# Evictions on ScalarE and elementwise work on GpSimd in a fused attention and expert layer

## The diff under test

In the main loop VectorE keeps the maxima, the low part of the maxima, the value times gate and the reciprocal. ScalarE evicts q and k (with the bias added), v, and y in two halves, each to SBUF; it evicts the gate's PSUM tile twice, as tanh and as a copy. GpSimd multiplies q and k by the rotary factors and forms all three parts, forms tanh times gate plus gate, weights y, normalises the attention output, and adds the biases to its projection. The bias of v is carried through Wout into the output bias. In the first phase the layer norm goes to GpSimd, and x reaches the output by one DRAM-to-DRAM transfer. The probabilities have three sets of buffers instead of two, their product with v comes two steps later instead of one, y is two tasks, some loops are unrolled, and the order of some DMA issues on SyncE changes.

```diff
-TASK_AT = {... 7: "value0", 9: "o", 10: "gate1", 11: "value1", 12: "c1", 14: "y"}
+TASK_AT = {... 7: "value0", 9: "gate1", 10: "value1", 11: "o", 12: "c1", 13: "y0", 14: "y1"}
# SyncE
-                sp.dma_start(out_rows[bass.ds(b * S, S), :].rearrange("(t p) d -> p t d", p=P), xb[:, par]
-                             ).then_inc(xb_out[par], DMA)
...
             store_parts(0)
+            sp.dma_start(out_rows, rows).then_inc(out_in, DMA)
...
-                if b + 2 < B:
-                    store_parts(b + 2)
-                if b > 0:
-                    store_rden(b - 1, 1 - par)
                 move_cmax(2 * b + 1, TASK_NO[b, "c0"])
                 store_oT(b, par, 0)
                 if b > 0:
+                    store_rden(b - 1, 1 - par)
                     spread_rden(b - 1, 1 - par)
                 if b + 2 < B:
+                    store_parts(b + 2)
                     fill_stacks(b + 2)
# TensorE
-                        if j == 2 and step:
-                            times_v((step - 1) // 16, (step - 1) % 16 // 4, (step - 1) % 4)
+                        if j == 1 and step >= 2:
+                            times_v((step - 2) // 16, (step - 2) % 16 // 4, (step - 2) % 4)
# ScalarE
-                nc.scalar.copy(split[:, n, 1, :], rest[:, n]).then_inc(middle_done, 1)
+                nc.scalar.activation(raw[:, n], misc, ACT.Identity, bias=bqk[:, n:n + 1]).then_inc(misc_free, 1)
...
+                nc.scalar.copy(v_ones[:, par, :, :, 0:HD], misc.rearrange("p (k h d) -> p k h d", k=KB, h=HEADS)
+                               ).then_inc(misc_free, 1)
...
                 elif name[0] == "g":
                     act.wait_ge(misc_done, no + 1)
-                    nc.scalar.activation(th[:], misc, ACT.Tanh, scale=0.5).then_inc(th_made, 1)
+                    after(act, gated_made, 2 * b + int(name[-1]))
+                    nc.scalar.activation(th[:], misc, ACT.Tanh, scale=0.5)
+                    nc.scalar.copy(gate[:], misc).then_inc(misc_free, 1)
+                elif name[0] == "y":
...
+                    nc.scalar.copy(y_raw[:, t:t + 2, :].rearrange("p t d -> p (t d)"), misc[:, t * P:(t + 2) * P]
+                                   ).then_inc(misc_free, 1)
# VectorE: scale_and_rotate, save_v, normalise, layer_norm and the eviction of y go; of the gate:
-                    nc.vector.scalar_tensor_tensor(gated[:], th[:], 1.0, misc, ALU.add, ALU.mult
-                                                   ).then_inc(misc_free, 1)
                 elif name[:-1] == "value":
                     dve.wait_ge(misc_done, no + 1)
+                    dve.wait_ge(gated_made, 2 * b + int(name[-1]) + 1)
# GpSimd
+            def layer_norm(b, par, u):
...
+                for t in range(T):
+                    last = nc.gpsimd.tensor_scalar(xn[:, u, t, :], xt[:, u, t, :], mean[:, par, t:t + 1],
+                                                   rstd[:, par, t:t + 1], ALU.subtract, ALU.mult)
...
+            def split_qk(b, first=0, end=SPLIT_STEPS):     # for n = 0, 1 in turn:
+                    if k == 0:
+                        op = nc.gpsimd.tensor_tensor(full[:, n], raw[:, n], emb, ALU.mult)
+                    elif k == 1:
...
+                        op = nc.gpsimd.tensor_copy(high, full[:, n])
+                    elif k == 2:
+                        op = nc.gpsimd.tensor_tensor(rest[:, n], full[:, n], high, ALU.subtract)
+                    elif k == 3:
+                        op = nc.gpsimd.tensor_copy(middle, rest[:, n])
+                    else:
+                        op = nc.gpsimd.tensor_tensor(low, rest[:, n], middle, ALU.subtract)
...
+            def gate_half(b, f):
+                pool.wait_ge(misc_free, TASK_NO[b, f"gate{f}"] + 1)
...
+                nc.gpsimd.tensor_tensor(gate_th[:], th[:], gate[:], ALU.mult).then_inc(gate_step, 1)
+                pool.wait_ge(gate_step, 2 * b + f + 1)
+                nc.gpsimd.tensor_tensor(gated[:], gate_th[:], gate[:], ALU.add).then_inc(gated_made, 1)
...
             for b in range(B):
-                if b + 2 < B:
-                    four_subtractions(b + 2)
                 if b > 0:
-                    pool.wait_ge(misc_free, TASK_NO[b - 1, "y"] + 1)
                     add_expert(b - 1)
-                    pool.wait_ge(misc_free, TASK_NO[b, "o"] + 1)
-                    add_attention(b - 1)
                 if b + 1 < B:
...
                     gather(b + 1)
+                if b + 2 < B:
+                    split_qk(b + 2)
+                gate_half(b, 0)
+                if b > 0:
+                    normalise(b - 1)
+                gate_half(b, 1)
+                if b > 0:
+                    add_attention(b - 1, TASK_NO[b, "o"])
```

More of the change, by code:

```diff
@@ L59, in v_task, with qk_task @@
     return TASK_NO[(None, "v") if b == 0 else (b - 1, "v")]
+def qk_task(b, n):
+    return TASK_NO[(None, ("q", "k")[n] + "1" * b) if b < 2 else (b - 2, "qk"[n])]
 def head(g, j):
@@ L124, in attention_and_experts @@
         bqk = sb("bqk", [P, 2])
-        bv_all = sb("bv_all", [P, D])
+        bv = sb("bv", [P, 1])
+        bv_wide = sb("bv_wide", [P, P])
         bout_all = sb("bout_all", [P, D])
-        xb = sb("xb", [P, 2, T, D])
+        bout_bv = sb("bout_bv", [P, D])
         xT = sb("xT", [P, 4, S])
@@ L176, in attention_and_experts @@
         att = sb("att", [P, T, D])
+        att_sum = sb("att_sum", [P, T, D])
         w12 = sb("w12", [P, 2, 2, FF])
@@ L183, in attention_and_experts @@
         th = sb("th", [P, S])
+        gate = sb("gate", [P, S])
+        gate_th = sb("gate_th", [P, S])
         gated = sb("gated", [P, S])
         hT = sb("hT", [P, NF, S])
+        y_raw = sb("y_raw", [P, T, D])
         ys = sb("ys", [P, T, D])
@@ L249, in attention_and_experts @@
         th_made = sem("th_made")
+        ys_made = sem("ys_made")
+        att_summed = sem("att_summed")
+        gate_step = sem("gate_step")
+        gated_made = sem("gated_made")
         gathered = [sem("gathered0"), sem("gathered1")]
@@ L366, in _ @@
             set_one_rows()
-            with sp.Fori(0, 2) as i:
-                phase1(first_rows, 4 * i)
+            phase1(first_rows, 0)
+            phase1(first_rows, 4)
             store_parts(0)
+            sp.dma_start(out_rows, rows).then_inc(out_in, DMA)
             phase1(first_rows, 8)
@@ L563, in times_v @@
                     last = nc.tensor.matmul(psum[32 * j:32 * j + 32, PV, :], v_ones[:, b % 2, i, head(g, j)[2], :],
-                                            probsT[:, 4 * (i % 2) + j, :], start=(i == 0), stop=(i == KB - 1))
+                                            probsT[:, 4 * (step % 3) + j, :], start=(i == 0), stop=(i == KB - 1))
                 last.then_inc(pv_done, 1)
@@ L593, in _ @@
             phase1(first_rows)
-            phase1(route_body, 4)
-            with pe.Fori(2, B // 4) as i:
+            for i in range(1, B // 4):
                 phase1(route_body, 4 * i)
@@ L639, in task @@
                                      ).then_inc(misc_done, 1)
-                elif name == "y":
+                elif name[0] == "y":
                     start_task(no)
-                    for t in range(T):
+                    for t in range(2 * int(name[1]), 2 * int(name[1]) + 2):
                         for f in range(NF):
@@ L683, in route_body @@
             def route_body(b, par, u):
-                if is_row(b, 5) or is_row(b, 6):
-                    middle_part(0, b - 5)
+                if is_row(b, 3):
+                    act.wait_ge(misc_free, 1)
+                    save_qk(1, 0, 0)
+                elif is_row(b, 4):
+                    save_qk(2, 0, 1)
+                elif is_row(b, 5):
+                    save_v(3, 0, 0)
                 act.wait_ge(xT_done, b + 1)
@@ L701, in _ @@
             phase1(route_body)
-            phase1(route_body, 4)
-            with act.Fori(2, B // 4) as i:
+            for i in range(1, B // 4):
                 phase1(route_body, 4 * i)
@@ L734, in save_oT, with save_att @@
                 nc.scalar.copy(oT[:, g % 2], psum[:, PV, :]).then_inc(oT_made, 1)
+            def save_att(no, b):
+                act.wait_ge(misc_done, no + 1)
+                after(act, att_summed, b)
+                nc.scalar.copy(att[:].rearrange("p t d -> p (t d)"), misc).then_inc(misc_free, 1)
             def task(b, s):
@@ L763, in _ @@
                         if j == 0:
-                            after(act, pv_done, step - 1)
-                        nc.scalar.activation(probsT[:, 4 * (s % 2) + j, :], psum[:, ST[m % 3], :], ACT.Exp, scale=SCALE
+                            after(act, pv_done, step - 2)
+                        nc.scalar.activation(probsT[:, 4 * (step % 3) + j, :], psum[:, ST[m % 3], :], ACT.Exp, scale=SCALE
                                              ).then_inc(exp_done, 1)
@@ L768, in _ @@
                             task(b, s - 1)
[L769 to L772, removed]
```

(99 more changed lines are left out.)

123 lines of the change are left out of this document (53 added, 70 removed).

## The computation

```python
xn = layernorm(x)                                   # x: 16 rows x 512 tokens x 128
qkv = xn @ Wqkv + bqkv                              # 16 heads of 8; rotary embedding on q and k
att = softmax(q @ k.T / sqrt(8)) @ v @ Wout + bout
logits = silu(xn @ router_w1) @ router_w2           # 16 experts
w, idx = top_k(softmax(logits over tokens), 32);  w = w / (sum(w) + 1e-9)
gate, value = silu(xn[idx] @ w1[e]), xn[idx] @ w2[e]
ffn = scatter_add(idx, ((gate * value) @ w3[e]) * w)
out = x + att + ffn
```

## The kernel as it stood

| | |
|---|---|
| median time | 996.71 us |
| profiled execution | 996.78 us, span 994.9 us |
| TensorE busy | 847.4 us (85%) |
| VectorE busy | 833.2 us (84%) |
| ScalarE busy | 656.5 us (66%) |
| GpSimd busy | 303.4 us (30%) |
| ScalarE copy of a 128x512 PSUM tile | 580 ns |
| granted TensorE clock, 216 to 960 us | 1.00 |
| chain that ended last | VectorE 41%, TensorE 38%, ScalarE 9% of the span |

### Profiler output for the unedited kernel

One profiled execution on the slowest core, in us unless ns is written; L12 is line 12 of the kernel. 1 busy time (PEld: TensorE's weight loads), 2 busy tenths in 40 slices (PEclk: granted clock), 3 DMA queues, 4 the chain that ended last, 5 costly groups with the idle time before them and its releaser, 6 DMA issues.

```text
span 994.9 us, 15074 instructions
## 1 busy us (share of the span) xinstructions
PE 847.4 (85%) x5032; PEld 253.3 (25%) x5032; DVE 833.2 (84%) x1568; ACT 656.5 (66%) x1274; POOL 303.4 (30%) x268
## 2 busy tenths in 40 slices
PE   5664849999999999999999999999999999999880
PEld 2211102222323232322222222222322232323220
DVE  6977788999888888888889898989898989898510
ACT  2233006777777777777777777777777777787870
POOL 4542105022423232332333232323332333232212
PEclk9888558999999999999999999999999999999995
DMA  6698512446363626363727273636454454622212
GB/s 198 180 298 217 155 36 86 74 109 103 111 112 87 132 66 149 64 159 57 164 49 172 36 169 53 163 59 144 79 138 85 108 102 105 104 54 38 41 21 45
DMA packets 108245, 107.53 MB, mean 108 GB/s; under 512 B 18685, under 2 KB 93054, under 8 KB 105086
## 3 DMA queue, kind: packets, MB, share of 16 engines
q1 hardware_dynamic: 87946, 93.47, 37.1%
q0 software_dynamic: 19712, 12.59, 10.6%
q10 hardware_dynamic: 512, 0.53, 0.3%
HBM read 54.11 MB, written 51.90 MB: 107 GB/s over the span
## 4 chain that ended last, share of the span: by engine, by line
DVE 41%; PE 38%; ACT 9%; issue 5%; DMA 4%; SPq 2%; POOL 0%; DVEq 0%; ACTq 0%; POOLq 0%
DVE mx L853 29%; PE psum L563 11%; PE psum L538 11%; ACT probsT L765 5%; PE psum L638 4%; PE psum L644 3%; DVE gated L974 2%; PE psum L516 2%; PE psum L571 2%; DVE hT L978 2%; ACT th L753 2%; DVE probsT L815 2%; PE psum L521 2%; PE psum L551 2%; DMA logits_dram<-lg 1%
## 5 line engine op out<-in xcount | busy, mean ns | idle before, releaser
L765 ACT ACTIVATE probsT<-psum 128x512 f32<-128x512 f32 x1024 | 564.6, 605 | 199.3 <-PE psum L551 195.8
L853 DVE TENSOR_REDUCE mx<-psum 128x1 f32<-128x512 f32 x1024 | 638.8, 679 | 63.5 <-PE psum L538 61.1
L538 PE MATMUL psum<-k_stack,q_stack 48*128 48x512 bf16 x1024 | 359.5, 396 | 53.4 <-DVE mx L853 35.2
L551 PE MATMUL psum<-q_stack,k_stack 50*128 50x512 bf16 x1024 | 344.3, 386 | 1.5 <-ACT probsT L765 1.3
L563 PE MATMUL psum<-probsT,v_ones 128*32 128x512 f32 x2048 | 273.6, 606 | 2.9 <-ACT probsT L765 0.7
L538 PEld LDWEIGHTS psum<-k_stack,q_stack 48*128 48x128 bf16 x1024 | 87.2, 93 | 471.8 <-DVE mx L853 447.7
L1058 POOL DMA_INDIRECT out_dram<-ys,idx_now x64 | 100.6, 1572 | 248.3 <-DMA out_dram<-ys,idx_now 226.3
L1035 POOL TENSOR_TENSOR rest<-full,split 128x512 f32<-128x512 f32 x32 | 36.9, 1154 | 210.1 <-DVE split L838 210.1
L551 PEld LDWEIGHTS psum<-q_stack,k_stack 50*128 50x128 bf16 x1024 | 85.1, 93 | 17.8 <-ACT probsT L765 16.3
L638 PE MATMUL psum<-xe,w 128*128 128x512 f32 x128 | 72.0, 645 | 6.0 <-DVE gated L974 6.0
L1052 POOL DMA_INDIRECT xg<-xn_rows,idx_now x64 | 63.6, 994 | 19.3 <-issue 14.6
(11 more groups left out here) (87 smaller groups left out, 499.5 us busy)
## 6 DMA issues: line engine op xcount, KB each, us to landing
stack_dram<-split SPq DMA_DIRECT2D x32, 384.0 KB
q_stack<-stack_dram SPq DMA_DIRECT2D x32, 384.0 KB, 6.8
k_stack<-stack_dram SPq DMA_DIRECT2D x32, 384.0 KB, 9.7
stack_dram<-split SPq DMA_DIRECT2D x32, 256.0 KB
o_dram<-oT SPq DMA_DIRECT2D x256, 18.0 KB
probsT<-in_L_attn_x_dram SPq DMA_DIRECT2D x16, 256.0 KB, 3.6
xn_rows<-probsT SPq DMA_DIRECT2D x16, 256.0 KB, 2.9
out_dram<-xb SPq DMA_DIRECT2D x16, 256.0 KB, 3.3
```

Of the source, the lines that this page charges most:

```text
L538: nc.tensor.matmul(psum[:, SM[n % 3], :], q_stack[rows, b % SLOTS, a, m * P:(m + 1) * P], k_stack[rows, b % SLOTS, a, :], start=True, stop ...
L551: nc.tensor.matmul(psum[:, ST[m % 3], :], k_stack[rows, b % SLOTS, a, i * P:(i + 1) * P], q_stack[rows, b % SLOTS, a, :], start=True, stop ...
L765: nc.scalar.activation(probsT[:, 4 * (s % 2) + j, :], psum[:, ST[m % 3], :], ACT.Exp, scale=SCALE).then_inc(exp_done, 1)
L853: nc.vector.tensor_reduce(mx[:, chunk % 2, at:at + 1], psum[:, SM[n % 3], :], AX_X, ALU.max).then_inc(max_done, 1)
```

## Forecast, written ahead of the run

The prediction took VectorE to bound the main loop, then ScalarE and VectorE together at 47 to 48.5 us a row, some 3.8 less: 997 - 57 (15 rows) + 4 (first phase) = 944 us, range 922 to 968.

## On the chip

Faster: a run takes 3.8% less time than it did.

The kernel after takes 959.60 us (median of four, 959.22 to 960.70) against 997.32 us for the kernel before, measured beside it: a ratio of 0.9623, 95% interval 0.9606 to 0.9640.

A forecast was written before the change was run, and what follows sets the result against it.

The forecast's parts named there:

- its mechanism: Main loop: VectorE is the bound, busy 46.9 of 52 us a row; passes leave it and the bound moves on.
- Its sum: Whole kernel: 997 us, less 57 us over 15 rows, plus 4 us in the first phase, gives 944 us.
- the forecast's 3.8 us a row: Main loop: a row becomes some 3.8 us shorter, from a sum of the longer side of each step.
- First failed step: Main loop: VectorE loses scalings, casts, gate products and three full-tile passes, 5.8 us a row, leaving about 41 us.
- Second failed step: Main loop: the bound passes to ScalarE and VectorE together, which hold each other up through TensorE's order; 47 to 48.5 us a row.
- ScalarE's load: Main loop: ScalarE loses two casts and gains about six full-tile evictions, 39.5 - 1.2 + 3.5, about 42 us a row.
- GpSimd's (30; 29.5): Main loop: GpSimd gains some twelve passes of up to 1.15 us, to 30 us or so a row, which fits.
- a wait of half a microsecond twice a row: Main loop, gate: two evictions and two GpSimd passes take about 3.5 us, close to a step's length, so this wait is allowed.
- 4 us of loss on the first phase: First phase: VectorE loses the layer norm, but GpSimd's layer norm and the 4 MB transfer cost 4 us net.
- The cause that it named second: First phase: the single 4 MB transfer goes ahead of later rows' stores and loads on SyncE's queue; part of 4 us lost.

## Review

### Why the prediction was right, and where its sum was off

The forecast was 944 us with a range of 922 to 968; the kernel took 959.6. Its direction held, and its mechanism for a part of the row. Its sum promised 53 us and 37 came. Two steps of it failed, and two parts of the gain had no term in it.

**The main cause: VectorE has less to do from q to the gather.** The forecast said that VectorE sets the main loop. The traces show that this holds in one stretch of the row above all, the five steps with q, k, v, one part of the maxima and the gather. There VectorE was busy 15.3 of 16.3 us before, and 16.1 of 16.5 us once the kernel before had a third set of probability buffers and the later product with v. Without its two scalings, its two casts and the pass over v it is busy 13.4 of 15.1 us. The stretch is 1.36 us shorter than with the buffers alone, about 20 of the 45 us by which the main loop became shorter (15 rows; this sum and the ones below are estimates from one row). The kernel after with seven idle passes a row on VectorE (multiplies whose result nobody reads) agrees: with 3.6 us more on VectorE this stretch was 2.3 us longer. In both cases about 1.3 us were free, and the rest came one for one. The passes that left had also held the tasks' PSUM bank, which the idle ones do not; that the two cases agree to 0.1 us leaves little for it.

That kernel took 1000.4 us, 41 us more than the kernel after, which looks as if VectorE's load were the whole gain. It is not: the idle passes brought 5.7 us of busy time a row where 4.1 had left, because one of them, with both inputs in SBUF, was under way for 2.7 us while GpSimd did two multiplies. That one step gave 2.3 of the 2.7 us that the row grew. The other six passes, about 3.6 us, cost 0.3 us together.

**What else gained.** The stretch with y went from 12.5 to 11.3 us, about 17 of the 45 us. Before, TensorE did y in one task of 2.05 us and VectorE stood 1.61 us without scores behind it; after, y is two tasks and no wait for scores is longer than 0.3 us. From the timeline of the kernel before:

```profile
352.49 2.05 PE L644 MATMUL psum<-w_sb,hT 128*128 128x128 f32 x16
...
354.90 0.69 DVE L853 TENSOR_REDUCE mx<-psum 128x1 f32<-128x512 f32 x1 [1.61 <-PE psum L538]
```

An idle pass put on VectorE in this stretch left its length as it was, so this part does not belong to VectorE's load. The split of y is the likely cause; it was not tried alone. The third set of buffers with the later product gave 5 us (991.3 us when only that was changed in the kernel before). The forecast's sum had no term for either. Another 0.5 us a row came in the steps with the second gate and o, where the order of the tasks and of the DMA issues on SyncE changed too, and no run assigned it; the steps with the first gate lost 0.3 us again. That the forecast's 3.8 us a row came near the measured 3.2 is in part luck: it put all of it on the engines' loads, and only 1.4 of the 3.2 us are shown to come from there.

**First failed step: the size of what leaves VectorE.** The forecast added the means of nine passes and got 5.8 us a row; the busy time fell by 4.1 us. Instructions of one engine overlap in the trace: four reductions of 0.68 us each show as one stretch of 2.47 us, that is 0.62 us for one in a sequence. And the reductions that stay overlap less once VectorE waits for scores between them: they come in pairs of 1.29 us. By the distances between starts the nine passes come to 5.2 us; the other 1.1 us went to the reductions that no longer overlap. A pass that leaves a busy engine is worth its distance to the next start, not its duration, and only beyond what the engine has free in that stretch.

**Second failed step: which engines set the row afterwards.** The forecast passed the bound to ScalarE and VectorE together. ScalarE's load was forecast well (42 us; 41.1 measured) and so was GpSimd's (30; 29.5). But TensorE is in it as well. In a step with a task it runs 3.13 us without a gap, and VectorE waits behind it 18 times a row, 5.0 us in all. In the stretch from q to the gather it is now busy 14.9 of 15.1 us. Leaving out about 2.5 us of matmuls a row shortened the row by 1.0 us (941.7 us in all); five more copies of the tasks' PSUM tile, 2.2 us of busy time on ScalarE, lengthened it by 0.9 us (974.8 us in all). No engine sets the row alone. The average of 0.4 us for each microsecond hides that it is all or nothing by step: half of the matmuls left out of v and of the second half of y gave 0.45 us each, left out of the gather and of the first half of y nothing. The forecast's 47 to 48.5 us a row did contain the 48.4 measured, but it started from 52 us, the length of a window that was chosen by eye, where a period was 51.6. So 3.8 us a row over 15 rows, 57 us, became 45.0 us.

The Trainium skill, in "Perfetto Trace Analysis", section "Identifying the Most-Contended Engine", warns that TensorE's matmul busy share does not tell how near it is to its limit, since matmuls are pipelined. This case agrees: that share was 47.8 of 51.6 us while TensorE waited for VectorE, and 46.0 of 48.4 us once it ran task steps without gaps. Only the order of starts told the two apart.

**The gate's move costs time.** The forecast allowed a wait of half a microsecond twice a row; the trace shows 0.58 and 0.54 us before the value's product. With the gate alone back on VectorE, and all other moves kept, the kernel took 952.9 us, 6.7 us less. The gate is first in a chain: tanh, copy, then two passes of 1.27 us on GpSimd, and VectorE, which takes its work in order, stands still for the result with its maxima behind it; TensorE then waits 0.90 us for VectorE to free a bank. Back on VectorE it costs 0.9 us of busy time a row and the row is still 0.4 us shorter, because VectorE's waits fall by 1.3 us and ScalarE does one eviction less per half. How much belongs to the wait and how much to the second eviction was not separated.

**The first phase and the end.** The forecast put 4 us of loss on the first phase; it was 5.7 us. The cause that it named second was the right one: the 4 MB transfer in the middle of the phase is ahead of the loads of later rows on the same queue, and VectorE waited 14.2 us for one row of x. Issued behind the phase it left the rest unchanged and the kernel took 951.1 us; the main loop then began 3.1 us earlier than in the kernel before. So with the layer norm on GpSimd, which runs there with a period of 4.2 us a row, the phase as a whole was no longer than before; the layer norm's move was not tried alone. The Trainium skill, in "DMA: Bandwidth & Descriptors", section "Queues, rings and completion order", says that SyncE's transfers share one row of rings and that each DMA engine takes descriptors in ring order; the wait of 14.2 us behind the one large transfer agrees.

The 2.4 us lost at the end have no term in the forecast. There the chain is bare, and two passes stand on GpSimd: the normalising took 0.69 us on VectorE and takes 1.26, and the sum with the biases, another 1.26 us, is new. From the start of the normalising to that of the last store that makes 1.7 us; the last store then took 9.6 us to the end of the span instead of 8.5. The last lines of the kernel after (timeline):

```profile
942.77 1.26 POOL L1053 TENSOR_TENSOR onorm<-num,rden_all 128x512 f32<-128x512 f32 x1 [7.10 <-DMA rden_all<-rden_dram]
944.08 2.07 PE L573 MATMUL psum<-wo,onorm 128*128 128x128 f32 x8 [14.35 <-POOL onorm L1053]
946.19 0.59 ACT L750 COPY att<-psum 128x512 f32<-128x512 f32 x1 [15.80 <-PE psum L573]
946.86 1.26 POOL L1057 TENSOR_TENSOR att_sum<-att,bout_bv 128x512 f32<-128x512 f32 x1 [2.83 <-ACT att L750]
948.42 1.37 POOL L1061 DMA_DIRECT2D out_dram<-att_sum  x1 [0.30 <-POOL att_sum L1057]
```

### What to carry to other kernels

Work that leaves the engine that sets a stretch is a gain there as long as nothing on the path waits for its new place: the passes for q, k and v gave about 20 us here, but the gate's move, whose result VectorE needed a step later, in order, cost 6.7 us. Price a pass by the distance between starts in a full stretch, and take the period from two occurrences of a line that runs once a row, not from a window. When a large load is taken off one engine, expect the next ones to be close behind: ask in each stretch of the period what each engine still has free, since work within that costs nothing and work beyond it counts in full. Before a run with filler work is believed, look at how long each filler pass lasted and in which step the time went. And a large transfer that nobody needs yet belongs behind the phase whose small transfers share its queue.

### What the runs showed of the hardware

The same multiply of two 128x512 float32 tiles in SBUF takes 0.68 us on VectorE and 1.27 us on GpSimd, 1.87 times as long. The Trainium skill, in "GPSIMD Engine Reference", section "Engine selection", says about twice for operations with two inputs, and the trace agrees. One input is no exception for small tiles: the layer norm's pass over 128x128 with two scalars per partition takes 0.79 us on GpSimd and 0.54 us on VectorE. GpSimd's much greater load did not slow the reductions on VectorE noticeably: 679 ns each before, 682 ns after, while GpSimd's share of the span went from 30% to 57%. Those reductions read PSUM. A VectorE pass with both inputs in SBUF was held up: the idle multiply of 0.68 us took 2.73 us when it started 0.34 us after two GpSimd multiplies of 2.50 us together, and it ended 0.57 us after them. The same happened in 13 rows (2.67 to 2.82 us).
